# The last bias of a cross attention added earlier, stores that turn the layout, and a new interleaving list

## The edit

GpSimd's addition of `beta3` moves from step `nm2` to step `c9` of each stream, once per group, and the counts of `a_scaled` follow. The stores from `XA` to `x_mid` now turn the layout themselves, in 32 pieces (`turned`); the 8 of them that belong to `s2 = 1` of stream B are issued by ScalarE's queue, as before the loads were. When all are in, two loads bring one half of `X` each, with a semaphore of its own. VectorE no longer waits before the mask: it waits for its stream's half at `ln`. In step `n1` of layer 0 the write of `R` comes after both groups' `yn`. `TURNS` is another list with the same steps for each stream; `XTURNS` stays.

```diff
--- before.py
+++ after.py
@@ -83,9 +83,9 @@
          "s1", "p1", "s2", "p2", "s3", "p3", "o", "onorm"]
 OUT = ["otr", "wo", "n2", "mtr", "gu0", "gu1", "gu2", "down"]
 ROUTE = ["eln", "etr", "elog", "ro0", "ro1", "ro2", "ec"]
-TURNS = ("AABAAABABABABBABAAABAABBAABABABABABBABAABAAAAAABAABABABBBBABAABAABABBABAAAABABABABABABABAABAABAA"
-         "BBABBABABABABABABABABABBABBBAABAAABBABBAABABABBABABBAABABABABBBBABAABAAABABAABBAABAABAABABABBABB"
-         "BBBBBAAABBBBABBABAABABBAABABABBBABBBABBABBBBAAABBABBAA")
+TURNS = ("AABAABAABAABBAABABABAABBAABAABABBAABAABBAAAAAAABBABABAABBABABAABABABAABAABABABBBABABABABAABAABAB"
+         "ABBABAAABBAABAABABABABABABABABABABABABAAABBBBBBBBBABAAABBABBABBBBBABABBBAABAAABAABABABBBABBAABBA"
+         "BBBABAABABBBAABABABAAABBBAABAABAABBBABABBBABBAABBBABAB")
 
 
 def cross_schedule():
@@ -293,8 +293,8 @@
              "a_var", "a_rstd", "a_norm", "a_scaled", "a_tr", "a_yT", "at_scores", "at_max", "at_exp", "at_pT", "at_out",
              "ca_read", "ff_up", "ff_h", "ff_out", "x_done"))
 
-        x_out = slots("x_out")
-        x_home, masks_made, d_steps = sem("x_home"), sem("masks_made"), sem("d_steps")
+        x_out, x_home = sem("x_out"), slots("x_home")
+        masks_made, d_steps = sem("masks_made"), sem("d_steps")
         d_var, d_rstd = sem("d_var"), sem("d_rstd")
         (q_r, q_ss, q_rr, q_h, q_tr, q_hT, q_proj, q_silu, q_sq, q_beta, q_vb, q_k, k_tr, k_bq) = map(sem, (
              "q_r", "q_ss", "q_rr", "q_h", "q_tr", "q_hT", "q_proj", "q_silu", "q_sq", "q_beta", "q_vb", "q_k",
@@ -341,11 +341,11 @@
         def gcols(t, g):
             return t[:, g * GW:(g + 1) * GW]
 
-        def home(g, a, s2):
+        def turned(g, a, s2):
 
             p0 = s2 * T + a * NJ + g * GT
-            return (X[p0:p0 + GT, :].rearrange("j (t d) -> j t d", d=D),
-                    gcols(x_mid, g)[a * S + s2:(a + 1) * S:2, :].rearrange("t (j d) -> j t d", d=D))
+            return (x_mid[p0:p0 + GT, :].rearrange("j (t d) -> t j d", d=D),
+                    gcols(XA, g)[a * S + s2:(a + 1) * S:2, :].rearrange("t (j d) -> t j d", d=D))
 
         def kv_part(g, c):
 
@@ -402,14 +402,14 @@
             load_ctx(1)
             for pr in range(2):
                 for u in range(NU):
-                    g = pr * NU + u
                     sp.wait_ge(x_done[pr], u + 1)
-                    sp.dma_start(gcols(x_mid, g), gcols(XA, g)).then_inc(x_out[u], 16)
-                for u in range(NU):
-                    sp.wait_ge(x_out[u], 16 * (pr + 1))
                     for a in range(NA):
                         for s2 in range(2 - pr):
-                            sp.dma_start(*home(pr * NU + u, a, s2)).then_inc(x_home, 16)
+                            sp.dma_start(*turned(pr * NU + u, a, s2)).then_inc(x_out, 16)
+            sp.wait_ge(x_out, 16 * 2 * NA * NG)
+            for pr in range(2):
+                half = slice(pr * NU * GW, (pr + 1) * NU * GW)
+                sp.dma_start(X[:, half], x_mid[:, half]).then_inc(x_home[pr], 16)
 
             for k in range(NU):
                 sp.wait_ge(s_omm[k], 2 * L - 1)
@@ -827,9 +827,9 @@
                 last.then_inc(done, 1)
 
             for u in range(NU):
-                act.wait_ge(x_out[u], 32)
+                act.wait_ge(x_done[1], u + 1)
                 for a in range(NA):
-                    act.dma_start(*home(NU + u, a, 1)).then_inc(x_home, 16)
+                    act.dma_start(*turned(NU + u, a, 1)).then_inc(x_out, 16)
             act.wait_ge(masks_made, 1)
             for kind, l, pr in STEPS:
                 pi = l * 2 + pr
@@ -976,14 +976,14 @@
                         g_, b_ = ((G1, BE1), (G2, BE2))[k - 1]
                         affine(g, g_, b_, st, a_scaled[pr])
                         if k == 2:
-                            pool.wait_ge(a_scaled[pr], NU + 2 * u + 1)
+                            pool.wait_ge(a_scaled[pr], 2 * NU + 2 * u + 1)
                             pool.tensor_tensor(r[g], y[g], bc(rowv[:, B2:B2 + 1, :], [P, GT, D]),
                                                ALU.add).then_inc(a_scaled[pr], 1)
-                    if kind == "nm2" and u == NU - 1:
-                        for k in range(NU):
-                            x_g = gcols(XA, pr * NU + k).rearrange("p (j c) -> p j c", j=GT)
-                            pool.tensor_tensor(x_g, x_g, bc(rowv[:, BE3:BE3 + 1, :], [P, GT, D]),
-                                               ALU.add).then_inc(a_scaled[pr], 1)
+                    if kind == "c9":
+                        pool.wait_ge(a_norm[pr], NU)
+                        x_g = gcols(XA, g).rearrange("p (j c) -> p j c", j=GT)
+                        pool.tensor_tensor(x_g, x_g, bc(rowv[:, BE3:BE3 + 1, :], [P, GT, D]),
+                                           ALU.add).then_inc(a_scaled[pr], 1)
 
             for kind, l, pr in STEPS:
                 for u in range(NU):
@@ -1165,7 +1165,7 @@
                         stats(st, lambda jj: r[g][:, jj, :], g, a_var[pr])
                     elif kind == "dn":
                         dve.wait_ge(ff_out[pr], u + 1)
-                        dve.wait_ge(a_scaled[pr], NU + 2 * u + 2)
+                        dve.wait_ge(a_scaled[pr], 2 * NU + 2 * u + 2)
                         st.after(dve.tensor_tensor(yn[g], banks[bank + (2 - 2 * u)].rearrange("p (j c) -> p j c", j=GT),
                                                    r[g], ALU.add))
                         stats(st, lambda jj: yn[g][:, jj, :], g, a_var[pr])
@@ -1180,7 +1180,7 @@
                     for u in range(NU):
                         g = pr * NU + u
                         dve.wait_ge(a_rstd[pr], 3 * NU + u + 1)
-                        dve.wait_ge(a_scaled[pr], 3 * NU + u + 1)
+                        dve.wait_ge(a_scaled[pr], NU + u + 1)
                         st.reached(done[u])
                         for jj in range(GT):
                             last = dve.scalar_tensor_tensor(out=tile_of(XA, g, jj), in0=yn[g][:, jj, :],
@@ -1202,7 +1202,6 @@
             st.after(dve.tensor_scalar(tril[:, 0:T // 2], tri32, first, None, ALU.mult))
             dve.tensor_scalar(tril[:, T // 2:T], tri32, second, first, ALU.mult, ALU.add).then_inc(masks_made, 1)
             dve.wait_ge(masks_made, 1)
-            dve.wait_ge(x_home, 16 * 2 * NA * NG)
             for m in range(C16):
                 last = dve.memset(below[:, m, :], 0.0)
             st.after(last)
@@ -1237,6 +1236,7 @@
                     bank = 4 * pr + 2 * u
                     b0, b1 = banks[bank], banks[bank + 1]
                     if kind == "ln":
+                        dve.wait_ge(x_home[pr], 16)
                         stats(st, lambda jj: gcols(X, g)[:, jj * D:(jj + 1) * D], g, d_var)
                         dve.wait_ge(d_var, i + 1)
                         dve.tensor_scalar(ss[g][:, :], mv[g][:, :, 1], 1.0 + EPS_RMS, EPS_RMS * EPS_LN, ALU.mult,
@@ -1246,9 +1246,12 @@
                         dve.wait_ge(q_rr, i + 1)
                         normed(lambda jj: gcols(X, g)[:, jj * D:(jj + 1) * D], lambda jj: yn[g][:, jj, :], g,
                                rln[g]).then_inc(q_h, 1)
-                        dve.wait_ge(d_rstd, i + 1)
-                        normed(lambda jj: gcols(X, g)[:, jj * D:(jj + 1) * D],
-                               lambda jj: gcols(R, g)[:, jj * D:(jj + 1) * D], g).then_inc(q_r, 1)
+                        if u == NU - 1:
+                            for k in range(NU):
+                                gk = pr * NU + k
+                                dve.wait_ge(d_rstd, gk + 1)
+                                normed(lambda jj: gcols(X, gk)[:, jj * D:(jj + 1) * D],
+                                       lambda jj: gcols(R, gk)[:, jj * D:(jj + 1) * D], gk).then_inc(q_r, 1)
                     elif kind == "n1":
                         dve.wait_ge(q_rr, i + 1)
                         if l == 1:
```

## What the kernel has to compute

```python
x = x + xattn(_layernorm(x), ctx_1024, w1, b1, w2, b2, g1, beta1, g2, beta2, g3, beta3)
x = x + attn(_layernorm(x), Wq, Wk, Wv, Wb, Wo, onorm_w, norm1_w, norm2_w, Wg, Wd, final_norm_w)
x = x + ffn(_layernorm(x), gate_w, gate_bias, w_gate, w_up, w_down, sh_gate, sh_up, sh_down)

# xattn, y: one row of tokens per batch of 64, 32 tokens of 128
sa = attention(y, y, y, causal=True)
y = layernorm(y + sa, g1, beta1)
ca = attention(y, Z, Z, causal=False)          # Z: 257 keys
y = layernorm(y + ca, g2, beta2)
ff = relu(y @ w1 + b1) @ w2 + b2
y = layernorm(y + ff, g3, beta3)               # the last norm; beta3 is its bias

# attn: the 64 and the 32 change places (the sequence runs over 64), two layers of a
# delta-rule recurrence with 8 heads of 16, each followed by a gated MLP
# ffn: 32 experts of width 64, 8 chosen for each token, and a shared expert
```

## Baseline

| what | value |
|---|---|
| measured time, median | 760.31 us |
| time of the profiled execution | 759.03 us |
| its span | 757.2 us |
| PE busy | 619.0 us (82%) |
| VectorE busy | 461.9 us (61%) |
| ScalarE busy | 256.7 us (34%) |
| GpSimd busy | 97.0 us (13%) |
| chain that ended last | PE 64%, DVE 22%, ACT 5%, DMA 3%, POOL 2%, issue 2%, SP's queue 1% |
| mean granted TensorE clock | 0.855 of full speed |

### Profiler output for the unedited kernel

One profiled execution on the slowest core, in us unless ns is written; L12 is line 12 of the kernel. 1 busy time (PEld: TensorE's weight loads), 2 busy tenths in 40 slices (PEclk: granted clock), 3 DMA queues, 4 the chain that ended last, 5 costly groups with the idle time before them and its releaser, 6 DMA issues.

```text
span 757.2 us, 15614 instructions
## 1 busy us (share of the span) xinstructions
PE 619.0 (82%) x6608; PEld 428.6 (57%) x6608; DVE 461.9 (61%) x1124; ACT 256.7 (34%) x555; POOL 97.0 (13%) x140
## 2 busy tenths in 40 slices
PE   2777951885789999695899599977888799999995
PEld 2534641575688869455698598776444344444442
DVE  5746594878966354747827843476556845555552
ACT  1455510653321623553642034204323132222221
POOL 2535452300000001201100001011011000000000
PEclk9888985855589999999758659976899999999998
DMA  9994021000000000000000041000032263333321
GB/s 345 298 368 165 1 81 31 0 2 2 2 3 3 3 1 3 0 2 1 2 2 3 1 121 60 1 3 0 1 84 62 64 164 86 97 97 111 88 80 28
DMA packets 18981, 46.68 MB, mean 62 GB/s; under 512 B 3456, under 2 KB 8192, under 8 KB 18656
## 3 DMA queue, kind: packets, MB, share of 16 engines
q1 hardware_dynamic: 18368, 45.43, 19.5%
q10 hardware_dynamic: 544, 0.26, 0.1%
HBM read 43.32 MB, written 2.36 MB: 60 GB/s over the span
## 4 chain that ended last, share of the span: by engine, by line
PE 64%; DVE 22%; ACT 5%; DMA 3%; POOL 2%; issue 2%; SPq 1%; DVEq 0%; POOLq 0%
PE psum L751 7%; PE psum L746 7%; PE psum L756 7%; PE psum L683 6%; PE psum L594 5%; PE psum L560 4%; PE psum L621 3%; PE psum L709 3%; PE psum L712 3%; PE psum L672 3%; PE psum L665 2%; PE psum L718 2%; PE psum L571 2%; DVE yr L1285 2%; DVE pcT L1285 2%
## 5 line engine op out<-in xcount | busy, mean ns | idle before, releaser
L930 ACT ACTIVATE arena<-psum 128x512 f32<-128x512 f32 x68 | 40.6, 598 | 134.8 <-PE psum L746 119.2
L1361 DVE TENSOR_TENSOR arena<-psum,arena 128x512 f32<-128x512 f32 x64 | 44.2, 691 | 59.2 <-PE psum L751 57.4
L756 PE MATMUL psum<-arena,wed_sb 128*128 128x512 f32 x128 | 66.3, 599 | 0.0
L774 ACT ACTIVATE arena<-psum 128x512 f32<-128x512 f32 x56 | 33.3, 601 | 70.8 <-PE psum L560 41.9
L1366 DVE TENSOR_TENSOR arena<-arena 128x512 f32<-128x512 f32 x64 | 44.3, 692 | 13.4 <-PE psum L756 13.2
L560 PE MATMUL psum<-arena 32*64 32x128 f32 x1024 | 44.4, 341 | 6.0 <-ACT arena L774 4.3
L950 POOL TENSOR_TENSOR ve<-ss,eps_rms 128x4 f32<-128x4 f32 x16 | 3.7, 229 | 337.3 <-ACT yr L825 249.4
L560 PEld LDWEIGHTS psum<-arena 32*64 32x64 f32 x1024 | 39.1, 173 | 12.2 <-ACT arena L774 5.6
L751 PE MATMUL psum<-yT,weu_sb 128*128 128x512 f32 x68 | 35.8, 609 | 8.3 <-DVE arena L1361 8.3
L756 PEld LDWEIGHTS psum<-arena,wed_sb 128*128 128x128 f32 x128 | 24.6, 192 | 31.1 <-issue 22.3
L1312 DVE TENSOR_TENSOR arena<-psum,small 128x1024 f32<-128x1024 f32 x24 | 28.2, 1216 | 14.2 <-PE psum L665 14.2
(11 more groups left out here) (283 smaller groups left out, 1281.7 us busy)
## 6 DMA issues: line engine op xcount, KB each, us to landing
arena<-shares SPq DMA_DIRECT2D x64, 256.0 KB, 3.9
arena<-in_ctx_t SPq DMA_DIRECT2D x16, 514.0 KB, 9.0
arena<-in_ctx_z SPq DMA_DIRECT2D x16, 512.0 KB, 10.8
XA<-in_x SPq DMA_DIRECT2D x1, 1024.0 KB, 4.9
zlast<-in_ctx_last SPq DMA_DIRECT2D x4, 256.0 KB, 17.0
x_mid<-XA SPq DMA_DIRECT2D x4, 256.0 KB, 3.0
weg_sb<-in_we_gate SPq DMA_DIRECT2D x2, 512.0 KB, 6.5
weu_sb<-in_we_up SPq DMA_DIRECT2D x2, 512.0 KB, 7.6
```

The source lines that it names most:

```text
L756: pe.matmul(x3, wed_sb[:, (p - 1) % (NPAIR + 1), :], act_a[pr], start=(p == 0), stop=False, skip_group_check=True).then_inc(x_down[pr], 1)
L774: return act.activation(out_, in_, ACT.Copy, scale=scale)
L930: act.activation(act_g[pr], banks[4 * pr + 2 * (n % 2)], ACT.Silu).then_inc(x_silu[pr], 1)
L1361: dve.tensor_tensor(act_gu[pr], banks[4 * pr + 1], act_g[pr], ALU.mult).then_inc(x_gu[pr], 1)
```

## A guess before measuring

Bounds: the exchange alone between the blocks (12.9 us), then two streams sharing engines from 131 to 560 us, TensorE idle 64 us. Exchange and bias, 3.1 us less, gave 757.2; the list's 1 us gave 756.2, range 746 to 763.

## Measured

Change in run time: -2.5%.

The changed kernel takes 740.21 us (median of 4 runs, 737.46 to 742.61) against 759.49 us; the ratio is 0.9745, 95% interval 0.9708 to 0.9782. The profiled execution took 742.61 us, its span is 740.8 us.

The account below looks back on a forecast made before the run.

Parts of the forecast that it names:

- the exchange between the blocks: From the finished `XA` to the second block's first statistics: about 10.2 us instead of 12.9.
- The list of turns: Order of the two streams' steps: no row prices it, waits move both ways; 1 us of gain, most of the range.
- the 64 us of idling: TensorE's idle time from 131 to 560 us, 30.8 plus 33.6; the list decides how much of it there is.
- The issue: In the exchange: four stores in each of two queues, about 1.5 us, against some 2.8 us of issue before.
- The landing: In the exchange, the stores' landing: 4 to 6 us, taken from the old loads' 5.99.
- The load of a half: In the exchange, one load of half of `X`: 4 us, taken from the old store's 3.75.
- The four times listed for the old exchange: Before the change: store 3.75 us, some 2.8 us of issue, last loads 5.99, mask 1.3.
- The bias: GpSimd's addition moved away: VectorE's eight operations on stream A's `XA`, 8.48 us before, end some 2 us sooner.
- The 0.4 us forecast at the end of the cross attention: What moving the bias gains there, as stream B then waits for TensorE.
- The way to the slower side: New order lines up VectorE's inversions, adding 6 us idling; small stores land late: 766 us. Slower by over 0.3%: chance 0.16.

## Afterwards

### Why the prediction had the direction and missed the size

The prediction was 756.2 us, in a range of 746 to 763; the measured time is 740.2 us, 19.3 us below the 759.5 us of the kernel before. That the time would fall was right, and the exchange between the blocks gave a good reason for 3 us of it. For the new list no reason was given, so that it gains and does not lose is not something the prediction knew.

**The main cause, missed.** The list of turns was given 1 us of gain. It brings 17: the kernel before with nothing but the new list takes 741.9 us against 758.8. All of it lies in turns 93 to 160 (740.0 us with the new list in these turns alone, 759.9 us with it everywhere else). What these turns repair is one meeting in the second layer of the recurrence: stream B's extraction (`ext`, 9.2 us of VectorE) and inversion stood ahead of stream A's last solve steps and norm, with VectorE needed by both. A list that is the old one but for 30 turns, in which A's solve comes before B's extraction and B's inversion steps stand one by one between A's output steps, takes 742.6 us. With the inversion alone taken apart the kernel takes 750.0 us, and TensorE has a wait of 8.8 us left behind the extraction. With A's solve moved ahead, but the extraction and inversion left in one block in front of A's norm and the old order behind it, it takes 760.3 us, with a wait of 11.7 us for that block. So both moves are needed for the whole gain: taking the inversion apart brings 10 us by itself, and moving A's solve ahead brings nothing without it. What the block costs and what the old order behind it costs was not measured apart.

**The step that failed** is the term for the list: that no row prices it, that waits would move "some away and some in", and that this comes to 1 us. Rows could have put a size on it. In the kernel before, TensorE waits 7.8 us for stream B's extraction and 2.0 us for the eviction ahead of stream A's last solve product, and from 437.8 us on, as the inversion ends (439.4 us), it runs 16.3 us without a gap at a granted clock of 0.50. The two lists lie in the diff, and writing out which step of the other stream stands between these two names the meeting. The sum counted only the 64 us of idling as what a list can change. But between the same two points (stream A's second-layer products into lanes, and stream B's last solve product) the same 2087 products (2086 records after the change) took 11.4 us less busy time and only 3.8 us less idling. Products busy at half clock were a reserve that the sum left out. The inversion taken apart alone shortens this stretch by 5.2 us, all of it in busy time (7.7 us less, with 2.5 us more idling); moving A's solve ahead as well then takes away 6.7 us of idling and 2.9 us of busy time. That is how the traces divide the time, and not yet what caused it: how much of the 17 us is the waits' and how much the clock's is not settled. An attempt to hold the clock up by added wide products in the old order left it at 0.74 (0.76 before) and cost 10.4 us, so it says nothing on that.

**The exchange: right in sum, by luck.** Forecast were 10.2 us from the finished `XA` to the first statistics instead of 12.9; the trace shows 10.1. The eight traces with the old exchange have 11.9 to 13.5 us there, the two with the new one 10.1 and 10.3. But two terms missed and cancel. The issue was put at 1.5 us, for four stores in each of two queues. It takes 4.1 (113.00 to 117.09 us): a store that turns the layout holds the queue for 0.59 us where a load before took 0.32, and both groups of stream B finish so close together that eight stores stand in each queue. SyncE's queue is not even free for them: its 24 stores hold it without a break from 102.33 to 117.69 us, stream A's 16 until 112.6, when stream B's first group has been ready for 0.6 us. The landing, put at 4 to 6 us, takes 1.9. The load of a half, put at 4 from a store of half its size (256 KB and not 512), takes 3.97. The four times listed for the old exchange add up to 13.8 us and not to 12.9, as the store among them starts at 110.65 us, 1.0 us before `XA` is finished. The Trainium skill, page DMA: Bandwidth & Descriptors, section "Anatomy of one DMA — SWDGE (gpsimd) path", fits a fixed cost of about 2.0 us plus bytes / 436e3 for a DMA that GpSimd issues. For a store of 32 KB that would be 2.1 us and for the load of 512 KB 3.2 us (estimates); these DMAs are SyncE's, and the trace has 1.9 and 3.97. By time, the whole change without the new list gives 3.4 us (755.4 against 758.8 us), where 3.1 were forecast for exchange and bias together. The later write of `R`, which the sum left out, shows no effect: from the first statistics to the end of the span it is 617.7 us with it and the new list, and 617.8 with the new list alone.

**The bias.** That stream A's eight operations on `XA` would end "some 2 us" sooner is what the trace shows: 8.48 us before, 6.44 after (8.46 to 8.49 us in seven of the eight traces with the bias at its old place, 6.45 in the other one with it moved). In the eighth the same eight operations of the same code took 2.19 us, and the GpSimd operation beside them 3.96 instead of 1.3, so which engine is the slower one of the two is not fixed. The 0.4 us forecast at the end of the cross attention can't be seen: from its first statistics to the finished `XA` it is 101.6 to 104.7 us in the eight traces with the bias at its old place, and 104.4 and 102.7 us in the two with it moved. No run moved the bias alone.

**The way to the slower side** was real in kind. A long inversion of VectorE's with nothing for TensorE beside it does cost: with it in one block all of the 17 us are lost. But it was the old list that did this, not the new one, and the small stores did not land late.

### What to carry to other kernels

Where two streams share engines by a fixed order, look for the long steps of one engine alone and ask what the other stream needs of that engine behind them. Put the other stream's short chain first, and deal the long step out between steps that give TensorE wide work. All of this was shown at one such meeting; the same new list gained nothing in the first layer or in the experts. A change of order is worth pricing from the rows around such a meeting, and busy time at half clock belongs to what it can win, not the idling alone.

### What the runs showed of the hardware

- TensorE can run at half clock while it is busy without a gap: 16.29 of 16.29 us busy at a granted clock of 0.50, nearly all of it with small products (64 rows, 32 columns), behind waits of 7.8 and 2.0 us. The 128 products out of lanes in that window took 7.02 us, in the changed kernel 3.92. The window of the kernel before:

```profile
437.81:454.10 16.29, 16.29 (x266) 14.69 (x265) 6.43 (x25) 7.28 (x12) 0.00 (x0) 0.50 0.46 138
```

  The Trainium skill, page TensorE: Matmul & The Clock Gate, section "What's actually happening", has two states, 1.2 and 2.4 GHz, and says that "the default state is throttled, and activity releases the throttle". The granted clock of 0.50 is the lower of the two; the products took 1.8 times as long at it. That being busy brings the clock back is not what these 16.29 us show, and 16 wide products added in the wait ahead of them, which left 4.3 us of it open, did not keep it up (0.74 instead of 0.76).
- A DMA issue from SBUF to DRAM that turns the layout in pieces of 512 B held SyncE's queue for 0.59 us and landed 1.9 us after its start; the load of such pieces from DRAM held it for 0.32 us, and the last of 16 landed 5.99 us after the start of its issue.
